# Hyperbolic attention with heads in pairs, the visible keys alone, and one pipeline over both batches

### Which function is being tuned?

```python
importance = jax.nn.sigmoid(x @ Wimp.T + bimp)
spikes = (importance > spike_threshold).astype(x.dtype)
alpha = jax.nn.sigmoid(x @ Walpha.T + balpha)          # one value per row and head
q, k, v = ...                                          # x @ Wqkv.T + bqkv, by heads
scores_euclid = jnp.einsum('bhtd,bhsd->bhts', q, k) / math.sqrt(D)
safe_scale = jax.nn.sigmoid(qk_scale) * 1.5
qn = q / jnp.maximum(jnp.linalg.norm(q, axis=-1, keepdims=True), 1e-12) * safe_scale   # kn likewise
# expmap0(u): mink = sum(u[1:]**2) - u[0]**2; n = sqrt(max(mink, 1e-8))
#   space = sinh(n) * u[1:] / n; time = sqrt(1 + sum(space**2)); returns [time, space]
inner = -q_hyp[0] * k_hyp[0] + sum(q_hyp[1:] * k_hyp[1:])      # of each pair of rows
curv_k = softplus(log_k) + 1e-06
dist = jnp.arccosh(jnp.maximum(-inner, 1.0 + 1e-06))
scores = (1.0 - alpha) * scores_euclid + alpha * (-(dist * dist) / curv_k)
scores = jnp.where(causal, scores, -jnp.inf)
y = (jax.nn.softmax(scores, axis=-1) * spike_mask) @ v
return y @ Wout.T + bout
```

### What was edited?

Loading and clearing: the four row tiles are cleared by GpSimd while the weights load, no longer inside the points stage. Points: the squares are summed once (by ScalarE's Square and one reduction), the norm, the Minkowski product and the time component are all worked out from that sum on 128 x 128 tiles, and the rows are written once, with the scale applied on the way; the curvature's logarithm and its table loads move beside the projections. Turns: ScalarE and VectorE copy alternate banks. Scores: two heads in neighbouring 32-row tiles of TensorE form a pair, with 384 columns a head (128 keys for the first query tile, 256 for the second), so one instruction handles 2 x 384. Both batches are one pipeline: all 16 pairs go through the hyperbolic product first, then plain product, maximum, exponent, transposes and values batch by batch. The sums of the weights come out of the product with v, since v's padding holds a 1 in row 16 of each head's 32; a product with a selecting matrix spreads them, VectorE takes their reciprocal and scales the turned result, which goes to the output projection as it is, with the output weight padded to 512 rows (four chunks of 128, before two). In `gemms` the new argument `scalar` is a list of ScalarE instructions issued ahead of the jobs. The diff is cut; the lines that it removes stand in the kernel above and are left out, but for one.

```diff
+    NAMES = ("qE", "kE", "qH", "kH")
     with pool(nc, "l1a") as p:
-        w = Weights(nc, p, "L1_attn", arrays, specs)
+        w = Weights(nc, p, "L1_attn", arrays, specs, now=False)
...
+            load(nc, w.loads, pool_engine=[lambda n=n: nc.gpsimd.memset(rows[n][:], 0.0) for n in NAMES])
...
+            gemms(nc, K, project_rows(w["qk"], 512, xnT, lambda t: vadd(nc, qk[:, t, :, :].rearrange("p h d -> p (h d)"), w["bqk"]), "v")
+                  + project_rows(w["gates"], H + 1, xnT, lambda t: (lambda ps, step: nc.scalar.activation(gates[:, t, :], ps, ACT.Sigmoid)),
+                                 "s", bias=w["bgates"], ones=ones)
+                  + project_rows(w["v"], 512, xnT, lambda t: vadd(nc, v[:, t, :], w["bv"]), "v"),
+                  scalar=[lambda: nc.scalar.activation(soft[:], w["log_k"], ACT.Abs),
+                          lambda: nc.scalar.activation(soft[:], soft[:], ACT.Exp, scale=-1.0),
+                          lambda: nc.scalar.activation(soft[:], soft[:], ACT.Ln, bias=K["ones"][:, 0:1]),
+                          lambda: nc.scalar.activation(safe[:], w["qk_scale"], ACT.Sigmoid)])
...
+                    gp.wait_ge(om_ready, 1)
+                    nc.gpsimd.tensor_tensor(heads("qE")[:, :, :, 0:16], qk[:, :, of["q"], :], over(om[:], 16), ALU.mult).then_inc(plain_ready, 1)
+                    gp.wait_ge(plain_ready, 1)
                 @block.scalar
                 def _(act):
+                    nc.scalar.activation(sq[:], qk[:], ACT.Square).then_inc(squares_ready, 1)
+                    act.wait_ge(sums_ready, 1)
+                    nc.scalar.activation(norm[:], norm[:], ACT.Sqrt).then_inc(norms_ready, 1)
+                    nc.scalar.copy(heads("kE")[:, :, :, 0:16], qk[:, :, of["k"], :])
+                    act.wait_ge(times_in, 1)
+                    for n in ("q", "k"):
+                        nc.scalar.activation(heads(n + "H")[:, :, :, 0], time[:, :, of[n]], ACT.Sqrt, bias=K["ones"][:, 0:1]).then_inc(times_ready, 1)
+                    act.wait_ge(times_ready, 2)
...
+                    dve.wait_ge(squares_ready, 1)
+                    step(V.tensor_reduce(space[:], sq[:].rearrange("p t h d -> p (t h) d")[:, :, 1:16], AX.X, ALU.add))
+                    V.tensor_tensor(flat(norm), flat(space), first, ALU.add).then_inc(sums_ready, 1)
+                    V.tensor_tensor(flat(mink), flat(space), first, ALU.subtract).then_inc(dve_step, 1)
+                    V.tensor_scalar(spikes[:], gates[:, :, H], w["threshold"], None, ALU.is_gt).then_inc(dve_step, 1)
+                    V.scalar_tensor_tensor(out=coef[:], in0=gates[:, :, 0:H], scalar=-1.0, in1=curv[:].unsqueeze(1).to_broadcast([P, NT, H]),
+                                           op0=ALU.mult, op1=ALU.mult).then_inc(dve_step, 1)
+                    step.n += 3
                     dve.wait_ge(norms_ready, 1)
+                    step(V.tensor_scalar(norm[:], norm[:], 1e-12, None, ALU.max))
+                    step(V.reciprocal(norm[:], norm[:]))
+                    step(V.tensor_scalar(norm[:], norm[:], safe[:, 0:1], 1.5, ALU.mult, ALU.mult))
+                    step(V.tensor_tensor(series[:], norm[:], norm[:], ALU.mult))
+                    step(V.tensor_tensor(mink[:], mink[:], series[:], ALU.mult))
+                    step(V.tensor_scalar(mink[:], mink[:], 1e-8, None, ALU.max))
                     coefs = [1.0]
                     for k in range(1, 9):
                         coefs.append(coefs[-1] / (2 * k * (2 * k + 1)))
+                    step(V.tensor_scalar(series[:], mink[:], coefs[8], None, ALU.mult))
+                    for k in range(7, 0, -1):
+                        step(V.scalar_tensor_tensor(out=series[:], in0=series[:], scalar=coefs[k], in1=mink[:], op0=ALU.add, op1=ALU.mult))
+                    step(V.scalar_tensor_tensor(out=norm[:], in0=series[:], scalar=coefs[0], in1=norm[:], op0=ALU.add, op1=ALU.mult))
+                    step(V.tensor_tensor(time[:], norm[:], norm[:], ALU.mult))
+                    V.tensor_tensor(time[:], time[:], space[:], ALU.mult).then_inc(times_in, 1)
+                    step(V.tensor_scalar(norm[:, :, of["k"]], norm[:, :, of["k"]], -1.0, None, ALU.mult))
+                    for n in ("q", "k"):
+                        step(V.tensor_tensor(heads(n + "H")[:, :, :, 1:16], qk[:, :, of[n], 1:16], over(norm[:, :, of[n]], 15), ALU.mult))
+            gemms(nc, K, [(P, NTOK, [("turn", rows[n][:, t, k * P:(k + 1) * P], t * P) for t in range(NT)],
+                           (vcopy if k % 2 else scopy)(nc, turned[n][:, k, :]), "v" if k % 2 else "s") for n in NAMES for k in range(4)])
+        hyperbolic_softmax(nc, K, turned, coef, spikes, v, attT, ahead)
+        add_to_residual(nc, K, X, w["o"], attT, 4, w["bo"])
...
+    PAIRS, QUADS, W, SLOTS = B * H // 2, B * H // 4, 3 * P, 3
+    HALF = PAIRS // B
+    cols = [slice(0, P), slice(P, W)]
+    order = [("hyper", k) for k in range(PAIRS)]
+    for b in range(B):
+        own = range(b * HALF, (b + 1) * HALF)
+        order += [("plain", own[0]), ("plain", own[1])]
+        for k in own:
+            order += [("plain", k + 2)] * (k + 2 in own) + [("turn", k)]
+    place = {one: n for n, one in enumerate(order)}
+    with pool(nc, "hyp") as p:
+        D = p.sb("D", [P, B * H, W])
+        R = p.sb("R", [P, B * H, W])
+        top = p.sb("top", [P, PAIRS, TB, 2])
...
+        banks = p.ps("banks", [P, 2 * SLOTS, 512])
+        psY = p.ps("psY", [P, 2, T])
+        psN = p.ps("psN", [P, 2, T])
+        def pair(kind, k):
+            n = place[kind, k] % SLOTS
+            return banks[:, 2 * n:2 * n + 2, 0:W]
+        def both(x, k):
+            return x[:, 2 * k:2 * k + 2, :]
+        def line(x, k):
+            return both(x, k).rearrange("p h n -> p (h n)")
...
+                def slot_free(kind, k):
+                    n = place[kind, k]
+                    if n >= SLOTS:
+                        before, i = order[n - SLOTS]
+                        pe.wait_ge({"hyper": root_in, "plain": scores_made, "turn": turn_copied}[before], i + 1)
+                def products(dst, q, k, pair, first):
+                    b, c, half = pair // HALF, pair % HALF // 2, pair % 2
+                    for t in range(TB):
+                        for j in range(2):
+                            r = slice(64 * half + 32 * j, 64 * half + 32 * j + 32)
+                            last = nc.tensor.matmul(dst[:, j, cols[t]], q[r, c, (b * TB + t) * P:(b * TB + t + 1) * P],
+                                                    k[r, c, b * T:b * T + (t + 1) * P], start=first, stop=first or t == TB - 1)
+                    return last
+                def scores(k):
+                    slot_free("plain", k)
+                    for j in range(2):
+                        nc.tensor.matmul(pair("plain", k)[:, j, :], K["ident16"], K["steps16_q"], start=True, stop=False)
+                    products(pair("plain", k), turned["qE"], turned["kE"], k, False).then_inc(plain_ready, 1)
+                def turn(k):
+                    slot_free("turn", k)
+                    pe.wait_ge(exp_ready, k + 1)
+                    for j in range(2):
+                        for i in range(3):
+                            last = nc.tensor.transpose(pair("turn", k)[:, j, i * P:(i + 1) * P], D[:, 2 * k + j, i * P:(i + 1) * P], K["ident"])
+                    last.then_inc(turn_ready, 1)
+                def values(g):
+                    pe.wait_ge(turn_copied, 2 * g + 2)
+                    if g:
+                        pe.wait_ge(y_copied, g)
+                    b = g // (QUADS // B)
                     for kt in range(TB):
                         for j in range(4):
+                            h = 4 * (g % (QUADS // B)) + j
+                            last = nc.tensor.matmul(psY[32 * j:32 * j + 32, g % 2, kt * P:T], v[:, b * TB + kt, 32 * h:32 * h + 32],
+                                                    R[:, 4 * g + j, kt * T:kt * T + T - kt * P], start=kt == 0, stop=kt == TB - 1)
                     last.then_inc(y_ready, 1)
+                def spread_sums(g):
+                    pe.wait_ge(y_copied, g + 1)
+                    if g:
+                        pe.wait_ge(inverted, g)
                     else:
+                        pe.wait_ge(spikes_copied, 1)
+                    nc.tensor.matmul(psN[:, g % 2, :], K["sel32"], yP[:, g % 2, :], start=True, stop=True).then_inc(spread_ready, 1)
+                for t in range(NT):
+                    last = nc.tensor.matmul(psN[:].rearrange("p a n -> p (a n)")[:, t * P:(t + 1) * P], spikes[:, t:t + 1].to_broadcast([P, P]), K["ident"],
+                                            start=True, stop=True)
+                last.then_inc(spikes_spread, 1)
+                for k in range(PAIRS):
+                    slot_free("hyper", k)
+                    products(pair("hyper", k), turned["qH"], turned["kH"], k, True).then_inc(hyper_ready, 1)
+                for b in range(B):
```

(130 more changed lines are left out.)

154 lines of the change are left out of this document (18 added, 136 removed).

### What does the profiler show before the change?

One profiled execution on the slowest core, in us unless ns is written; L12 is line 12 of the kernel. 1 busy time (PEld: TensorE's weight loads), 2 busy tenths in 40 slices (PEclk: granted clock), 3 DMA queues, 4 the chain that ended last, 5 costly groups with the idle time before them and its releaser, 6 DMA issues. The chain is left out here.

```text
span 2879.8 us, 38973 instructions
## 1 busy us (share of the span) xinstructions
PE 2417.5 (84%) x15028; PEld 1410.1 (49%) x15032; DVE 1557.3 (54%) x2488; ACT 1059.0 (37%) x1954; POOL 332.0 (12%) x626
## 2 busy tenths in 40 slices
PE   3999999698996989999974995885887979787778
PEld 1344444345895644444433553341226847465447
DVE  4787778232221567888836774225996433232433
ACT  2566666321111327777741551122222233021310
POOL 2552000010000200000000550000000000010100
PEclk8899999897998989999986567986778989898879
DMA  6977443110553996555400001001003250110200
GB/s 187 240 183 166 90 88 48 46 47 11 214 229 139 269 267 148 100 94 120 63 29 0 11 1 56 27 1 60 1 0 112 95 219 29 51 41 0 96 1 8
DMA packets 108218, 258.38 MB, mean 90 GB/s; under 512 B 11808, under 2 KB 83072, under 8 KB 94080
## 3 DMA queue, kind: packets, MB, share of 16 engines
q1 hardware_dynamic: 101696, 203.58, 26.8%
q0 software_dynamic: 2736, 39.37, 4.0%
q10 hardware_dynamic: 3600, 12.91, 1.1%
HBM read 211.00 MB, written 44.83 MB: 89 GB/s over the span
## 5 line engine op out<-in xcount | busy, mean ns | idle before, releaser
L664 DVE TENSOR_REDUCE sta_parts<-sta_psA 128x1 f32<-128x1024 f32 x544 | 625.7, 1187 | 186.7 <-PE sta_psA L581 185.0
L722 ACT ACTIVATE sta_probs<-sta_psS 128x512 f32<-128x512 f32 x1056 | 575.8, 596 | 273.8 <-PE sta_psS L592 271.8
L592 PE MATMUL sta_psS<-L_xattn_qS,L_xattn_kst 99*128 99x256 bf16 x2112 | 355.8, 278 | 11.5 <-ACT sta_probs L722 6.6
L581 PE MATMUL sta_psA<-L_xattn_kst,L_xattn_qS 99*128 99x512 bf16 x1088 | 293.3, 387 | 46.0 <-PEq L59 31.2
L592 PEld LDWEIGHTS sta_psS<-L_xattn_qS,L_xattn_kst 99*128 99x128 bf16 x2112 | 161.3, 98 | 259.1 <-ACT sta_probs L722 183.9
L601 PE MATMUL sta_psO<-sta_probs,L_xattna_V 128*32 128x256 f32 x2560 | 189.5, 385 | 0.0
L581 PEld LDWEIGHTS sta_psA<-L_xattn_kst,L_xattn_qS 99*128 99x128 bf16 x1088 | 104.2, 99 | 130.7 <-DVE sta_parts L664 43.7
L202 ACT ACT_TABLE_LOAD x14 | 18.0, 1283 | 335.4 <-PEq L59 316.6
L2288 PE MATMUL l2t_psY<-l2t_hc,top_consts_weights 128*128 128x512 f32 x128 | 95.7, 867 | 27.6 <-DVE l2t_hc L2324 27.5
L601 PE MATMUL sta_psO<-sta_probs,L_xattn_V 128*32 128x256 f32 x1536 | 114.2, 388 | 0.0
L1006 ACT ACTIVATE sht_probs<-sht_psS 128x768 f32<-128x768 f32 (+1 forms) x64 | 55.3, 864 | 147.2 <-PE sht_psS L850 98.1
(11 more groups left out here) (618 smaller groups left out, 4149.1 us busy)
## 6 DMA issues: line engine op xcount, KB each, us to landing
L_xattn_kst<-L_xattn_keys SPq DMA_DIRECT2D x186, 136.0 KB, 5.0
L_xattn_kst<-L_xattn_keys SPq DMA_DIRECT2D x186, 128.0 KB, 4.6
L_xattn_values<-prj_rows SPq DMA_DIRECT2D x64, 256.0 KB, 3.8
L_xattn_keys<-prj_parts SPq DMA_DIRECT2D x32, 384.0 KB, 4.0
L_xattna_V<-in_ctxV SPq DMA_DIRECT2D x5, 2048.0 KB, 11.6
L_xattna_V<-L_xattn_values SPq DMA_DIRECT2D x5, 2048.0 KB, 11.1
l2f_W<-in_M SPq DMA_DIRECT2D x10, 1024.0 KB, 7.6
L_xattn_keys<-sta_bparts SPq DMA_DIRECT2D x24, 384.0 KB, 7.1
```

The costliest lines, as they stand in the source:

```text
L581: last = nc.tensor.matmul(psA[:, u % 2, col:col + rhs.shape[1]], lhsT, rhs, start=True, stop=True)
L592: last = nc.tensor.matmul(psS[:, at % 2, j * T:(j + 1) * T], lhsT, rhs, start=True, stop=True)
L664: nc.vector.tensor_reduce(into(parts[:, u // n % 2]), view(psA[:, u % 2, :]), AX.X, ALU.max).then_inc(max_taken, 1)
L722: nc.scalar.activation(probs[:, u % NP, i * 512:(i + 1) * 512], psS[:, at % 2, :], ACT.Exp, scale=scale).then_inc(probs_ready, 1)
```

### How fast was the old version?

| what | value |
|---|---|
| median of three runs | 2880.79 us (2879.87 to 2880.88) |
| profiled execution: time, span | 2881.66 us, 2879.8 us |
| busy share of the span: PE, DVE, ACT, POOL | 84%, 54%, 37%, 12% |
| mean granted TensorE clock | 0.873 of full speed |
| first instruction of the block's normalization | 1506.44 us after the start |
| squares of q and k begin (points stage) | 1536.02 us |
| VectorE reads the first hyperbolic product of batch 0, of batch 1 | 1586.87 us, 1666.14 us |
| table load of the next block's normalization | 1753.69 us |

### Faster or slower?

The kernel now needs 2.4% less time.

The kernel takes 2809.61 us, the median of four runs (2807.94 to 2812.88), where it took 2880.55 us before: 70.9 us less, a ratio of 0.9755 with a 95% interval of 0.9739 to 0.9772. The profiled execution's span went from 2879.8 to 2811.0 us, 68.8 us less. The table cuts it at starts read in the two traces; a normalization is cut where its square root begins on ScalarE.

A forecast was written before the change was run, and what follows sets the result against it. The prediction took VectorE to pace the hyperbolic half, with TensorE joining it in the plain half. Savings of 24 us (points and turns) and 42 us (scores), near 66 us, gave 2814 us, range 2787 to 2838.

The forecast's parts named there:

- Points and turns: Points and turns of the block: from 50.9 us to 27 us, a saving of 24.
- five passes over 128 x 2048 and two reductions: Points: these and some thirty small steps leave VectorE's chain; each pass takes 2.29 us.
- Scores: Scores of the block: about 116 us where two batches took 158, a saving of 42.
- 32 us for the hyperbolic phase: Scores, hyperbolic phase: two VectorE instructions of about 1 us each a pair of 768 columns, 16 pairs.
- 63 us of VectorE work for the plain one: Scores, second phase: about 2.65 us a pair plus about 1.3 us for the sums' reciprocals and products, 16 pairs.
- 7 us at the end of each batch: Scores: VectorE waits for exponent, turn, values and spreading at each batch's end, some 7 us twice.
- 7 us where TensorE is the later one: Scores: 7 us added because TensorE will sometimes be later than VectorE.
- TensorE's 3 to 6 us a pair: Scores: the time TensorE needs for each pair, depending on its clock.
- the overlap that the forecast counted on: Scores: the two heads of a pair overlap on TensorE; otherwise, with a low clock, about 2890 us.
- The slower side: Scores: without overlap and at a low clock, 32 + 160 us, kernel about 2890 us; chance of slower 0.02.
- Projections, output and the rest: Weight loading and projections stay; the output projection's doubled contraction is paid by the missing turn of y.
- The sum: Whole kernel: 24 us from points and turns plus 42 from scores, near 66 us saved.

### Why the prediction came out, and where its steps did not

**The measured cause.** The block lost 78.3 us in the trace, 23.0 of them in points and turns and 54.8 in the scores, and later blocks whose code is untouched gave 8.8 us back, nearly all of it the L2 cross attention at a lower granted clock. The scores have a hyperbolic phase (roots and logarithms) and a plain one (plain products to the product with v). The larger part, 31.9 of the 54.8 us, went in the hyperbolic phases, 30.1 us in each batch before and 28.4 us for both now: VectorE's two instructions there, which set the pace, fell from 53.6 to 30.3 us, and its wait of 3.9 us for GpSimd at the change of phase in each batch is gone. The other 22.9 us went in the plain phases (96.2 to 73.3 us), where TensorE was the limit before: in two stretches of 35 us it was busy 34.8 and 34.7 us, at a granted clock of 0.50, the 1.2 GHz level. The change took 43.5 us of plain products off it (66.3 to 22.8 us), partly since the granted clock averaged 0.75 over the plain phases after.

Four parts were undone one at a time. With all keys the scores grew by 13.8 us, with a pipeline for each batch by 11.9, and with the radicand from two SBUF operands by 6.9. With the two heads of a pair in one row tile they grew by 22.7 us, of which the 12.8 us in the plain phases count here: in the hyperbolic phase the heads of the kernel before overlapped already. These sum to 45.4 us beside a gain of 54.8. Effects of parts that are undone alone need not add up, so this gives the size of each part, not an exact split. One part was not undone: before, VectorE copied half of the transposed weights, for 11.1 us, and waited 14.2 us for them; now ScalarE copies them all, between plain products.

**Points and turns: forecast 24 us, measured 23.0.** The step that five passes over 128 x 2048 and two reductions leave a chain on VectorE with nothing beside it was right. With the old arithmetic alone put back, the kernel took 2829.21 us and the stage grew by 18.8 us. Of the other 4.2 us the traces place 2.5 in two short instructions of VectorE, which took 1.18 and 1.74 us before, while GpSimd cleared the row tiles, and 0.22 and 0.18 us in that run, where the clearing lies earlier; 1.7 us lie in the turns, 13.8 us before and 12.1 in that run.

**Scores: forecast 116 us, measured 101.7.** This term was mis-sized. The forecast had 32 us for the hyperbolic phase, 63 us of VectorE work for the plain one, and 21 us in which VectorE waits: 7 us at the end of each batch, and 7 us where TensorE is the later one. The trace has 28.4 us for the first (two instructions of 768 columns, 0.95 us each, a pair every 1.78 us), 60 us of work in the second (2.34 us a pair instead of 2.65, and eight times 2.6 us for the sums), and 13.3 us of idle time. About half of the error lies in the waits, and there two terms missed in opposite ways. At the end of a batch VectorE waited 1.0 us, 2.0 in all instead of 14, as it had sums of earlier heads to scale in the meantime. For plain products it waited 10.2 us instead of 7, in three waits of each batch, within the first 18 us of its plain phase; the granted clock there was mostly low, 0.50 from 1589.4 to 1604.1 us and 0.56 from 1627.3 to 1641.0 us, and 0.88 and 0.89 behind that. TensorE's 3 to 6 us a pair were the right size: it was busy 55.8 us in the plain phases, 3.5 us a pair. A pair's eight products took 1.65 us of that at the low clock and 0.92 us at the high one. The saving also counted from 158 us, twice the first batch's distance; the trace has 156.5 us.

**Row tiles: the overlap that the forecast counted on is there.** The hyperbolic products are busy 26.1 us in all and the plain ones 22.8 us, and with both heads of a pair in one tile 43.8 and 42.1 us, with equal instructions; at the low clock a pair's eight plain products took 1.65 us and 2.92 us. The Trainium skill's page TensorE: Matmul & The Clock Gate, section Part 3: Packing small matmuls — row/col tiling, says that products in different 32-row tiles of the array run concurrently; the trace agrees by these numbers.

**The slower side.** The prediction's way to a slower kernel was that the heads don't overlap while the clock stays low, at about 2890 us, with 5.4 us of products a pair. The run with both heads of a pair in one tile took 2830.32 us; its granted clock averaged 0.69 in the plain phases, and inside the scores VectorE waited 33.4 us for products instead of 10.2. The scenario was overpriced: a pair's eight products without overlap took 2.92 us at the low clock. The 5.4 us were eight times the mean of one product's entry in the trace, 0.67 us, but entries of successive products overlap: four products of 256 columns took 2.07 us together before the change, not 2.7, and half of a pair's products now have 128 columns. In the hyperbolic phase neighbouring pairs still overlapped in that run; no run took that away as well.

**Projections, output and the rest: forecast as unchanged.** Here the prediction saw no change, and there were three. The stretch from normalization to points fell by 3.5 us. The output projection grew by 3.0 us, its longer contraction not fully paid by the turn that went; the products of its first 128 rows took 3.5 us at a granted clock of 0.55, those of the next three groups of 128 took 2.0 us each at 1.00. And the prediction had no term for later blocks, which took 8.8 us. The L2 cross attention alone grew by 7.6 us. In eight traces with the same code for that block, one of each kernel, it took 134.8, 135.3, 136.7, 138.1, 138.2, 141.5, 142.4 and 142.4 us; its granted clock went with that, 0.89 for the two shortest, 0.86, 0.85 and 0.85 for the next three, and 0.82, 0.81 and 0.81 for the longest. With a pause of 4.9 us ahead of it, and the same TensorE work before, it took 136.7 us instead of 142.4, and the kernel took 2810.93 us, about as long as without the pause. With the old points it took 135.3 us behind the same scores. So the loss isn't fixed by what the changed block leaves behind. That it hangs on the moment at which the block is reached was argued, not shown: it may differ as much between executions of one kernel. What sets the granted clock at a given moment isn't settled by these runs.

**The sum.** Forecast 66 us, measured 70.9 us (68.8 us in the trace). The scores gave 13 us more than forecast, and 9 us that the prediction had no term for were lost behind the block; that these nearly offset each other, and the total came so near, is luck.

### What carries over to other kernels?

Where small contractions keep TensorE busy at the low clock, look first at which row tile each product uses: putting the heads of a pair in different tiles was worth 12.8 us in the plain phases here, about as much as leaving out a quarter of the columns (13.8 us). Check the operands of VectorE's instructions that run beside GpSimd; one read from PSUM in place of SBUF took 0.75 us off each that ran beside its additions. And read the untouched blocks behind a change before adding a gain up: one of them took 5.7 us less in a run that added nothing but a short pause ahead of it.

### What did the hardware show that was not expected?

An instruction of VectorE with two SBUF operands took 1.70 us beside a GpSimd addition and 0.95 us without one; GpSimd's additions lengthened as well, from 1.81 to 2.17 us in the mean. With one operand in PSUM it stayed at 0.95 us beside the same additions. The Trainium skill's page SBUF — State Buffer, section Who interferes with whom, says that a VectorE instruction with two SBUF inputs contends with a GpSimd instruction that reads SBUF; the trace agrees, with 0.75 us lost by VectorE on each of the eight beside the first additions.

An untouched block of 134.8 us became up to 7.6 us longer, with the same 680 instructions on TensorE and only the granted clock different, 0.81 instead of 0.89. In the changed kernel that clock averaged 0.53 from 1812 to 1845 us, right behind 20 us at 1.0 with TensorE busy 18.0 us of them, while TensorE was still busy 27.3 of those 33 us.
